# Cross attention: the two heads of a pair on halves of the array

### What is the reference?

```python
H = 16
D = 64
...
sim = jnp.einsum('bihd,bjhd->bhij', q, k) * SCALE
k2 = rel_k[dist]
sim = sim + jnp.einsum('bihd,ijd->bhij', q, k2) * SCALE
attn = jax.nn.softmax(sim, axis=-1)
out = jnp.einsum('bhij,bjhd->bihd', attn, v)
out = out + jnp.einsum('bhij,ijd->bihd', attn, rel_v[dist])
...
out = out + stream(Wk_ip, Wv_ip, ctx_i) * (jnp.tanh(alpha) + 1.0)
out = out + stream(Wk_ap, Wv_ap, ctx_a) * (jnp.tanh(beta) + 1.0)
out = out.reshape(b, nq, INNER)
return out @ Wo + bo
```

### What does the change do?

Scores are now computed for both heads of a pair at an even head: the unmasked queries and keys of one head are taken from its own 64 partitions, and the matmuls of the two heads alternate, into two of three banks chosen by BANK_OF. The read-out is done once a pair with 64 columns of values for each head, into the two partition halves of one bank, and a single copy takes both. The output projection shares that bank. The masked queries, their staging on GpSimd, and their semaphores are gone.

```diff
@@ -717,7 +717,7 @@
     BAND_ROWS = 7
     DEEP = 4
     LAG = 3
-    Q_DEEP = 8
+    BANK_OF = (0, 1, 2, 0, 1, 2, 0, 1, 2, 0, 1, 2, 0, 1, 0, 2)
 
     with ExitStack() as ctx:
         def sb(name, shape, dt=F32):
@@ -748,8 +748,6 @@
         v_ap_dram = nc.dram_tensor("c_v_ap_scratch", (B * FAR, INNER), F32, kind="Internal").ap()
         q_b = sb("q_b", [P, PAIRS, L])
         k_b = sb("k_b", [P, PAIRS, L])
-        q_z = sb("q_z", [P, Q_DEEP, L])
-        one_half = sb("one_half", [P, 2])
 
         q_of = [q_b[:], near_flat[:, 0:PAIRS * L].rearrange("p (a n) -> p a n", n=L)]
         k_of = [k_b[:], near_flat[:, PAIRS * L:2 * PAIRS * L].rearrange("p (a n) -> p a n", n=L)]
@@ -769,10 +767,9 @@
         z_inv = sb("z_inv", [P, DEEP, 2, 3])
         banks = ctx.enter_context(nc.psum_tensor("c_banks", [P, 8, BANK], F32))
         pj = [banks[:, 0, :], banks[:, 1, :]]
-        s_bank = [banks[:, 2 + i, :].rearrange("p (a n) -> p a n", a=2) for i in range(2)]
+        s_bank = [banks[:, i, :].rearrange("p (a n) -> p a n", a=2) for i in (2, 3, 6)]
         t_bank = [banks[:, 4 + i, :].rearrange("p (a n) -> p a n", a=2) for i in range(2)]
-        o_bank = [banks[:, 6 + i, :].rearrange("p (a n) -> p a n", a=2) for i in range(2)]
-        y_bank = banks[:, 6, 0:L]
+        o_bank, y_bank = banks[:, 7, 0:L], banks[:, 7, L:2 * L]
 
         loaded, kv_loaded = sem("loaded"), sem("kv_loaded")
         far_loaded, far_turned, far_copied, far_done, far_kept, far_stored = (sem(n) for n in (
@@ -791,7 +788,6 @@
         normed, turned, t_copied, rel_saved, out_done, o_copied = (sem(n) for n in (
             "normed", "turned", "t_copied", "rel_saved", "out_done", "o_copied"))
         y_done, y_added = sem("y_done"), sem("y_added")
-        half_marked, q_staged = sem("half_marked"), sem("q_staged")
         band_loaded, band_ready, rv_done = sem("band_loaded"), sem("band_ready"), sem("rv_done")
         rv_copied = [sem("rv_copied0"), sem("rv_copied1")]
         yt_done, yt_ready, yr_done, yr_added = (
@@ -862,31 +858,13 @@
 
             nc.gpsimd.tensor_copy(rel_b[:, 0, 0:5, :], rel[:, 0:5, :]).then_inc(first_staged, 1)
 
-            def stage_q(slot, n):
-
-                nc.gpsimd.tensor_scalar(q_z[:, n % Q_DEEP, :], q_of[slot][:, n // 2, :], one_half[:, n % 2:n % 2 + 1], 0.0,
-                                        ALU.mult, ALU.add).then_inc(q_staged, 1)
-
-            pool.wait_ge(half_marked, 3)
-            for c in range(2):
-                pool.wait_ge(pj_copied[c], 3)
-            for n in range(Q_DEEP):
-                stage_q(0, n)
-
             def body(b, slot, last=False):
                 for n in range(H):
-                    if n + Q_DEEP == H and not last:
-                        for c in range(2):
-                            pool.wait_ge(pj_copied[c], b * UNITS + (UNITS + 3))
                     pool.wait_ge(z_ready, b * H + (n + 1))
                     for seg, (k0, k1) in enumerate(SEG):
                         ins = nc.gpsimd.tensor_tensor(e_b[:, n % DEEP, :, k0:k1], e_b[:, n % DEEP, :, k0:k1],
                                                       bcast(z_inv[:, n % DEEP, :, seg], k1 - k0), ALU.mult)
                     ins.then_inc(normed, 1)
-                    if n + Q_DEEP < H:
-                        stage_q(slot, n + Q_DEEP)
-                    elif not last:
-                        stage_q(1 - slot, n + Q_DEEP - H)
                     if not last:
                         ins = nc.gpsimd.tensor_copy(rel_b[:, 1 - slot, n, :],
                                                     rel[:, bass.ds(b * H + (H + n), 1), :].rearrange("p a n -> p (a n)"))
@@ -968,7 +946,7 @@
                         after(act, turned, b * H + (n + 1 - DEEP))
                         for a in range(2):
                             for seg, (k0, k1) in enumerate(SEG):
-                                ins = nc.scalar.activation(e_b[:, n % DEEP, a, k0:k1], s_bank[n % 2][:, a, k0:k1], ACT.Exp,
+                                ins = nc.scalar.activation(e_b[:, n % DEEP, a, k0:k1], s_bank[BANK_OF[n]][:, a, k0:k1], ACT.Exp,
                                                            bias=nmax[:, n % DEEP, a, seg:seg + 1],
                                                            accum_out=z_sum[:, n % DEEP, a, seg:seg + 1])
                         ins.then_inc(exp_done, 1)
@@ -979,10 +957,7 @@
                         if pair == 0:
                             after(act, y_done, b)
                         act.wait_ge(out_done, b * H + (2 * pair + 2))
-                        for a in range(2):
-                            half = slice(a * DH, (a + 1) * DH)
-                            ins = nc.scalar.activation(o_b[half, pair, :], o_bank[pair % 2][half, a, :], ACT.Copy)
-                        ins.then_inc(o_copied, 1)
+                        nc.scalar.activation(o_b[:, pair, :], o_bank, ACT.Copy).then_inc(o_copied, 1)
 
             act.wait_ge(far_stored, 16 * len(FAR_ROWS))
             batches(nc.scalar, body)
@@ -1002,10 +977,6 @@
             dve.wait_ge(loaded, 16 * (len(LOADS) + 1))
             nc.vector.tensor_copy(rel_k0[:], rel_k[:, 0:1]).then_inc(rel_k0_ready, 1)
             dve.wait_ge(rel_k0_ready, 1)
-            nc.vector.memset(one_half[:], 0.0).then_inc(half_marked, 1)
-            dve.wait_ge(half_marked, 1)
-            for a in range(2):
-                nc.vector.memset(one_half[a * DH:(a + 1) * DH, a:a + 1], 1.0).then_inc(half_marked, 1)
             nc.vector.tensor_scalar(rel_k[:], rel_k[:], rel_k0[:], None, ALU.subtract).then_inc(rel_k_ready, 1)
             dve.wait_ge(act_setup, 1)
             nc.vector.tensor_scalar(factor[:], factor[:], 1.0, None, ALU.add).then_inc(act_setup, 1)
@@ -1071,7 +1042,7 @@
                         dve.wait_ge(scored, b * H + (n + 1))
                         after(dve, exp_done, b * H + (n + 1 - DEEP))
                         for seg, (k0, k1) in enumerate(SEG):
-                            ins = nc.vector.tensor_reduce(nmax[:, n % DEEP, :, seg], s_bank[n % 2][:, :, k0:k1], AX_X,
+                            ins = nc.vector.tensor_reduce(nmax[:, n % DEEP, :, seg], s_bank[BANK_OF[n]][:, :, k0:k1], AX_X,
                                                           ALU.max, negate=True)
                         ins.then_inc(max_done, 1)
                     if 1 <= n <= H:
@@ -1232,15 +1203,17 @@
                 pe.wait_ge(first_staged, 3)
                 after(pe, rel_staged, b)
                 for n in range(H + LAG + 1):
-                    if n < H:
-                        pe.wait_ge(q_staged, b * H + (n + 1))
+                    if n < H and n % 2 == 0:
                         after(pe, exp_done, b * H + (n - 1))
                         for a in range(2):
-                            ins = nc.tensor.matmul(s_bank[n % 2][:, a, :], q_z[:, n % Q_DEEP, a * P:(a + 1) * P],
-                                                   k[:, n // 2, :], start=(a == 0), stop=(a == 1),
-                                                   skip_group_check=True)
-                        nc.tensor.matmul(s_bank[n % 2][0:NEAR, 0, 0:TEXT], rel_b[:, slot, n, :], ident[0:TEXT, 0:TEXT],
-                                         start=False, stop=True, skip_group_check=True).then_inc(scored, 1)
+                            for par in range(2):
+                                half = slice(par * DH, (par + 1) * DH)
+                                nc.tensor.matmul(s_bank[BANK_OF[n + par]][:, a, :], q_of[slot][half, n // 2, a * P:(a + 1) * P],
+                                                 k[half, n // 2, :], start=(a == 0), stop=(a == 1), skip_group_check=True)
+                        for m in range(n, n + 2):
+                            nc.tensor.matmul(s_bank[BANK_OF[m]][0:NEAR, 0, 0:TEXT], rel_b[:, slot, m, :],
+                                             ident[0:TEXT, 0:TEXT], start=False, stop=True,
+                                             skip_group_check=True).then_inc(scored, 1)
                     if n == 1 and not (isinstance(b, int) and b == 0):
                         project_out(b - 1)
                     if n in AT_HEAD and not last:
@@ -1254,21 +1227,23 @@
                                 ins = nc.tensor.transpose(t_bank[m % 2][:, kt, a * P:(a + 1) * P],
                                                           e_b[:, m % DEEP, a, kt * P:(kt + 1) * P], ident[:])
                         ins.then_inc(turned, 1)
-                    if n > LAG:
+                    if n > LAG and (n - LAG) % 2 == 0:
                         m = n - LAG - 1
+                        pair = m // 2
                         pe.wait_ge(t_copied, b * H + (m + 1))
-                        pair = m // 2
-                        if m % 2 == 0:
-                            after(pe, o_copied, b * PAIRS + (pair - 1))
-                        if m == 0:
+                        after(pe, o_copied, b * PAIRS + (pair - 0))
+                        if pair == 0:
```

(9 more changed lines are left out.)

### What did one profiled run look like?

One profiled execution on the slowest core, in us unless ns is written; L12 is line 12 of the kernel. 1 busy time (PEld: TensorE's weight loads), 2 busy tenths in 40 slices (PEclk: granted clock), 3 DMA queues, 4 the chain that ended last, 5 costly groups with the idle time before them and its releaser, 6 DMA issues. The chain is left out here.

```text
span 1852.7 us, 33870 instructions
## 1 busy us (share of the span) xinstructions
PE 1640.7 (89%) x9006; PEld 1200.1 (65%) x9008; DVE 1322.5 (71%) x2249; ACT 1298.0 (70%) x4096; POOL 1086.2 (59%) x1226
## 2 busy tenths in 40 slices
PE   5599999999999999789999999999689966999724
PEld 2456566666655666458888888878458964788613
DVE  6889989998998999636666666674423334676677
ACT  4699989998999899537777777773312225998323
POOL 1189988997999799406555565573173533332124
PEclk9599999999999999899999999999799987999855
DMA  1133323332333233310000000010224544232000
GB/s 43 40 95 104 106 92 100 104 107 86 103 107 102 85 104 106 122 55 4 9 9 9 6 4 8 6 40 2 88 94 158 201 139 106 66 86 57 22 19 23
DMA packets 75773, 130.47 MB, mean 70 GB/s; under 512 B 11027, under 2 KB 33691, under 8 KB 75275
## 3 DMA queue, kind: packets, MB, share of 16 engines
q1 hardware_dynamic: 70056, 106.81, 19.2%
q0 software_dynamic: 5600, 22.30, 3.5%
HBM read 117.69 MB, written 14.29 MB: 71 GB/s over the span
## 5 line engine op out<-in xcount | busy, mean ns | idle before, releaser
L292 POOL TENSOR_TENSOR m_work<-m_du,m_b_rows 128x1024 f32<-128x1024 f32 x256 | 600.4, 2366 | 135.6 <-DVE m_work L516 70.9
L516 DVE TENSOR_TENSOR_SCAN m_work<-m_banks,m_work 128x1024 f32<-128x1024 f32 x256 | 578.6, 2284 | 19.8 <-ACT m_banks L378 8.3
L378 ACT ACTIVATE m_banks<-m_delta,m_a_neg 128x510 f32<-128x510 f32 x512 | 363.0, 806 | 1.2 <-DVE m_work L516 1.2
L620 PEld LDWEIGHTS m_banks<-m_ident,m_work 128*128 128x128 f32 x2048 | 224.9, 142 | 145.2 <-DVE m_work L516 98.9
L620 PE MATMUL m_banks<-m_ident,m_work 128*128 128x128 f32 x2048 | 278.6, 279 | 22.2 <-DVE m_work L516 18.4
L971 ACT ACTIVATE c_e_b<-c_banks,c_nmax 128x77 f32<-128x77 f32 (+2 forms) x768 | 243.4, 342 | 72.8 <-DVE c_nmax L1074 71.9
L883 POOL TENSOR_TENSOR c_e_b<-c_e_b,c_z_inv 128x154 f32<-128x154 f32 (+2 forms) x384 | 170.2, 474 | 160.4 <-DVE c_z_inv L1083 158.4
L629 PE MATMUL m_banks<-m_hc,m_ident 128*128 128x512 f32 x512 | 263.3, 596 | 0.4
L394 ACT ACTIVATE m_hc<-m_banks,m_c_cols 128x256 f32<-128x256 f32 x512 | 244.2, 592 | 0.0
L389 ACT ACTIVATE m_hc<-m_banks,m_c_cols 128x256 f32<-128x256 f32 x388 | 196.1, 580 | 24.1 <-PE m_banks L620 24.1
L631 PE MATMUL m_banks<-m_hc,m_ident 128*128 128x512 f32 (+1 forms) x512 | 209.1, 490 | 0.0
(11 more groups left out here) (399 smaller groups left out, 2788.2 us busy)
## 6 DMA issues: line engine op xcount, KB each, us to landing
m_b_rows<-m_b_scratch SPq DMA_DIRECT2D x256, 256.0 KB, 3.1
h_v_stack<-h_piece_scratch SPq DMA_DIRECT2D x48, 96.0 KB
h_k_stack<-h_piece_scratch SPq DMA_DIRECT2D x144, 32.0 KB
c_weights<-in_c_weights SPq DMA_DIRECT2D x1, 3072.0 KB, 12.2
h_piece_scratch<-h_pieces SPq DMA_DIRECT2D x8, 384.0 KB, 2.8
e_x_sorted<-in_e_fill SPq DMA_DIRECT2D x1, 2838.0 KB
e_rows<-e_x_sorted SPq DMA_DIRECT2D x22, 129.0 KB, 3.0
e_y_back<-e_y_pairs SPq DMA_DIRECT2D x8, 256.0 KB, 4.8
```

Source lines behind the costliest of these rows:

```text
L292: nc.gpsimd.tensor_tensor(bx[slot % 2].rearrange("p (k n) -> p k n", k=CT), du[:, :, cols], over_k(b_rows[:, slot, :]), ALU.mult).then_inc ...
L378: ins = nc.scalar.activation(time(decay[slot % 2])[:, 2 * k:2 * k + 2, 1:], time(delta[:, k, cols])[:, :, 1:], ACT.Exp, scale=a_neg[:, k, ...
L516: nc.vector.tensor_tensor_scan(state[slot], decay[slot], bx[slot], 0.0, ALU.mult, ALU.add)\
L620: ins = nc.tensor.transpose(turned_block(i)[:, k * P:(k + 1) * P], state[slot % 2][:, k * QUARTER + i * P:k * QUARTER + (i + 1) * P], iden ...
```

### What were the times without the change?

| | before |
|---|---|
| measured time, median of 3 | 1857.43 us (1853.43 to 1858.12) |
| the profiled execution | 1854.45 us, span 1852.7 us |
| busy in the span | TensorE 89%, VectorE 71%, ScalarE 70%, GpSimd 59% |
| cross attention's head loop | from about 842 to 1271 us of the span |

### What happened to the run time?

Change in run time: +0.4%.

The changed kernel took 1863.77 us (median of 10 runs, 1858.61 to 1866.15) against 1857.78 us for the kernel before, a ratio of 1.004 with a 95% interval of 1.003 to 1.005: slower by 6 us, where 35 us less was predicted. One run of the kernel before, of 2542.06 us, is left out of the ratio. The profiled execution took 1858.86 us (span 1856.9 us).

A forecast was written before the change was run, and what follows sets the result against it. The prediction took TensorE to bound the kernel: 40 us saved on scores, 15 on masked-query waits, 13 on read-out, less 20 for form changes and 13 for ScalarE and dependences, gives 35 us saved: 1822 us, range 1785 to 1857.

The forecast's parts named there:

- TensorE sets the pace, so its savings count.: Cross attention: TensorE, busy 51.47 of 53 us a batch, sets the pace; halving its useless array work saves time.
- ScalarE and the dependences: Head loop: ScalarE and the dependence of a pair's scores on the exponentials take back 13 us of the saving.
- The waits for masked queries: TensorE's waits for masked queries, 19.8 us in all, mostly go: 15 us saved.
- Halves: Row halves overlap, column halves seem not to: scores save 40 us, read-out 13, a third of its possible 40.
- Changes of form: Switches of tiling form on TensorE may each show a 0.16 us tail, three a pair: 31 us, 20 counted as loss.

### Why was the prediction wrong?

The main cause, outright: the matmuls got 88 us cheaper, as the scores of a pair fell from 1.74 to 1.07 us and its read-out from 1.72 to 1.01, but TensorE was not the pace of the new order, so what it saved became waits: in four batches they rose from 6.5 to 37.0 us. Only 10.5 us came off between the heads of a batch, the boundaries between batches grew by 15.3 us, and behind the longest waits of a batch the granted clock fell to its lower level. The last of these decides the sign: with matmuls nobody reads put into the two longest waits of a batch, the same kernel took 1848.38 us, 15.4 us less than the 1863.77 us of the change and 0.45% less than the kernel before.

- **"TensorE sets the pace, so its savings count."** This is the step that failed. TensorE was busy 51.47 of 53 us in a batch before, which was true, but busy time at the limit says only that nothing else was slower, not how much slower the next one is. For heads 2 and 3 ScalarE has two heads of exponentials at 1.86 us and a copy of 0.30 us to do, about 4.0 us. They took 4.28 us before, with ScalarE idle for 0.24 of them, and take 4.39 us now: nothing to gain. Most other pairs of heads gained 0.3 to 0.9 us where the clock held. With the clock kept up, the heads of a batch take 40.31 us in place of 42.93, 18 us in seven batches, of the 77 us that seven eighths of the 88 make. The prediction let ScalarE and the dependences take back 13 us; what did not come off between the heads was some 59.
- **The waits for masked queries** were to give back 15 of 19.8 us. They went, but TensorE now waits for the exponentials at the same place, ahead of head 4's scores: 5.9 us in four batches before, 9.1 us now. The term gave nothing. The 19.8 us were also too much, since they add the waits of the matmul side, 13.0 us, to those of the weight load, 6.8 us, which fall into the same time.
- **The boundary was left out.** Between two batches there is a chain with no second head to hide it: exponentials, factors, transposes, copy, read-out, scores, maximum. Reading out by pairs lengthened it: VectorE's copy of head 14 waited 2.81 us for the read-out of heads 12 and 13. The paired read-out alone, put into the kernel before, lengthened the boundary from 11.36 to 12.95 us and the kernel took 1860.40 us, no faster than before (ratio 1.0026). With four buffers for the turned weights in place of two, the wait for that read-out was gone, the boundary 12.06 us, and the changed kernel took 1848.80 us. The rest of the change's 13.54 us went with the clock: with the two long waits filled the boundary took 12.88 us.
- **The clock was left out.** Before, the granted clock of the loop was 1.00, and the longest wait of TensorE in four batches was 1.5 us; now the clock is 0.96. Scores of 1.13 us take 2.08 behind a wait of 1.97 us, and a projection of 1.94 us takes 3.54 behind one of 2.28; behind a wait of 1.12 us the scores took their normal time. The Trainium skill, TensorE: Matmul & The Clock Gate, Part 1, says that the array's clock is gated to half its rate when TensorE is not busy; the trace agrees, with its 2.08 against 1.13 us. The gain of 15.4 us is more than the excess of 6 us, so the clock alone turns a small gain into the small loss.
- **Halves: right for the scores, too little for the read-out.** That neighbouring passes run together was right: the scores were put at 1.12 us a pair and measured 1.07. For the read-out only a third of its gain was counted, since an earlier stretch with 64-column weights needed 60 ns for each pass of 64 columns. It measured 1.01 us a pair, the whole gain. That stretch was no measure: what held its short passes was not told apart, and passes of 256 columns show no such cost.
- **Changes of form** were charged with 0.16 us each, three a pair, of which two thirds were counted, 20 us. Behind the last pass a change costs about 0.09 us: the next form starts 0.07 us before the modelled end of the last, where it started 0.16 us before it in the kernel before. The Trainium skill, TensorEngine Tiling (Array Packing), Key Properties, says that a change of the tiling mode drains the engine; the trace agrees that there is a cost, of that size. It was not what made the kernel slower: it is contained in the 1.07 and 1.01 us.
- **What stays open.** Which chain holds the heads with a projection is not settled. Taking the maxima of a pair together made the changed kernel 21 us slower (1884.66 us), and moving the read-out behind the next scores, with four buffers, made it 13 us slower than four buffers alone (1861.97 against 1848.80); in both the clock fell further, to 0.93, so neither run isolates one wait. That ScalarE sets the time of heads 2 and 3 is read from the trace and was not tried. The four buffers and the filling were not put together, and part of what the buffers gave came through the clock, so their gains need not add up.

### What carries over to other kernels?

Before counting on time saved on the busiest engine, work out the next engine's time for the same unit of work, and the chain at the places where nothing overlaps (here the end of a batch): the first bounds the gain, the second can lose it. When work is grouped into pairs, give each buffer between the engines twice the depth as well; two buffers in place of four cost 15 us here. And when TensorE gets faster than its feeders, look at the granted clock behind its longest waits: filling two waits of about 2 us a batch with matmuls nobody reads paid 15.4 us.

### What did the runs show of the hardware?

- In the half forms (64 rows, or 64 columns of weights) two float32 passes of 256 columns run at once. Their records start two by two, 7 ns apart, and the next two 0.21 us later; in the full form one starts every 0.216 us. These are the score passes in flight just before the next form, in the changed kernel, in the kernel before, and in the run with each head's matmuls issued one after another:

```profile
989.54 0.38 PE L1211 MATMUL c_banks<-c_k_b,c_q_b 64*128 64x256 f32 x2
...
983.02 0.38 PE L1239 MATMUL c_banks<-c_k_b,c_q_z 128*128 128x256 f32 x1
...
986.53 0.39 PE L1211 MATMUL c_banks<-c_k_b,c_q_b 64*128 64x256 f32 x2
```

- The program need not alternate the halves for this: in the last of these runs, where most neighbouring passes use the same half in the program's order, eight passes took 1.08 us and the kernel 1862.68 us, as with alternation. The trace does not name the half, so which passes ran side by side there is not shown.
- From 895 to 1213 us the clock of the changed kernel fell to 1.2 GHz seven times, each time just after a wait of 1.97 to 2.29 us; after three more waits of that length it did not fall, and after shorter ones never. With the paired read-out alone, four batches had the wait of 1.97 us and the clock fell after one of them. The step from head 4 to head 5 took 3.83 us in the third batch of the changed kernel and 5.52 us in the fourth.
- A kernel can get faster by more work: eight float32 matmuls a batch that nobody reads took 15.4 us off.
